# The window attention of a four-layer kernel: score products on two row halves, a 16-bit mask product and value products by halves

**Profiler page.** How to read it: one execution, slowest core, us unless ns; L and a number is a source line. 1 busy time by engine, 2 the same in 40 slices (tenths; PEclk the granted TensorE clock), 3 DMA queues, 4 the chain that set the end, 5 groups by cost and what they waited for, 6 DMA issues and landing times. The chain is left out here.

```text
span 1653.6 us, 35176 instructions
## 1 busy us (share of the span) xinstructions
PE 1547.6 (94%) x11898; PEld 1326.2 (80%) x11898; DVE 959.9 (58%) x2418; ACT 623.4 (38%) x1870; POOL 717.5 (43%) x840
## 2 busy tenths in 40 slices
PE   8999979999999878878599999988999999999998
PEld 6777768888888646777589999975888888888887
DVE  6555525565666596985754454436565555656553
ACT  2333346655555564546411111112333333333331
POOL 3222234444443387973343333225545454444431
PEclk9999979999999999887699999998999999999999
DMA  7677610000000000031432222310000000001000
GB/s 200 124 160 127 111 39 14 14 14 14 13 13 2 17 26 26 27 103 47 171 104 93 69 77 65 74 48 27 26 24 29 19 29 19 29 19 29 23 8 14
DMA packets 91152, 86.33 MB, mean 52 GB/s; under 512 B 11648, under 2 KB 81216, under 8 KB 90656
## 3 DMA queue, kind: packets, MB, share of 16 engines
q1 hardware_dynamic: 69920, 51.46, 13.3%
q0 software_dynamic: 6480, 17.70, 4.0%
q10 hardware_dynamic: 14640, 15.72, 2.7%
HBM read 45.53 MB, written 22.02 MB: 41 GB/s over the span
## 5 line engine op out<-in xcount | busy, mean ns | idle before, releaser
L717 POOL TENSOR_TENSOR probs<-probs,rs 128x384 f32<-128x384 f32 x128 | 105.0, 828 | 189.9 <-DVE rs L899 188.9
L2121 PE MATMUL n_psS<-f_XT,wgu 128*128 128x128 f32 x1536 | 182.3, 275 | 0.9 <-ACT f_XT L2241 0.8
L2121 PEld LDWEIGHTS n_psS<-f_XT,wgu 128*128 128x128 f32 x1536 | 176.6, 192 | 2.0 <-ACT f_XT L2241 1.6
L1779 POOL DMA_INDIRECT XE<-token_rows,held x71 | 71.4, 1006 | 160.5 <-PE e_psX L1798 144.5
L1808 PE MATMUL e_psH<-e_XT,e_W 128*128 128x128 f32 x1136 | 133.0, 275 | 0.8 <-DVE e_W L1880 0.8
L856 ACT ACTIVATE probs<-psS,nm 128x192 f32<-128x192 f32 x256 | 104.3, 419 | 70.8 <-DVE nm L895 64.4
L1808 PEld LDWEIGHTS e_psH<-e_XT,e_W 128*128 128x128 f32 x1136 | 129.8, 192 | 1.0 <-DVE e_W L1880 1.0
L895 DVE TENSOR_REDUCE nm<-psS 128x2 f32<-128x384 f32 x128 | 68.9, 553 | 106.2 <-PE psS L774 89.9
L1818 PE MATMUL e_psY<-w_experts,e_HT 128*128 x568 | 128.4, 379 | 0.0
L1849 ACT ACTIVATE e_HT<-e_psH 128x512 f32<-128x512 f32 x71 | 42.4, 598 | 215.1 <-PE e_psH L1808 215.1
L447 PE MATMUL psKV<-wkv,XT 128*128 128x384 f32 (+1 forms) x384 | 119.2, 460 | 0.8 <-ACT XT L497 0.8
(11 more groups left out here) (289 smaller groups left out, 3390.4 us busy)
## 6 DMA issues: line engine op xcount, KB each, us to landing
KD<-KV SPq DMA_DIRECT2D x256, 66.0 KB, 2.5
expert_out<-YE ACTq DMA_DIRECT2D x35, 256.0 KB, 2.3
w_experts<-in_w ACTq DMA_DIRECT2D x10, 512.0 KB, 4.6
X<-in_x SPq DMA_DIRECT2D x8, 512.0 KB, 6.7
x_turned<-XT SPq DMA_DIRECT2D x32, 128.0 KB, 2.3
XS<-x_turned SPq DMA_DIRECT2D x8, 512.0 KB, 4.0
token_rows<-o_XN SPq DMA_DIRECT2D x32, 128.0 KB, 1.7
out_x<-X SPq DMA_DIRECT2D x32, 128.0 KB
```

The lines of the kernel that those rows point to most:

```text
L717: nc.gpsimd.tensor_tensor(probs[:, b.q % 4, :, :], probs[:, b.q % 4, :, :], bc(rs[:, b.q % 4, :].unsqueeze(2), [P, 2, KEYS]), ALU.mult).th ...
L2121: mm = pe.matmul(bank[:, m * P:(m + 1) * P], wgu[:, h, f:f + P], FT[:, h, :], start=(m == 0 and h == 0), stop=(m == HALF - 1 and h == KC - ...
```

**Old kernel.**

| what | value |
|---|---|
| median of three runs | 1655.4 us (1653.67 to 1656.43) |
| span of the profiled execution | 1653.6 us |
| TensorE busy (PE) | 1547.6 us, 94% |
| VectorE busy (DVE) | 959.9 us, 58% |
| GpSimd busy (POOL) | 717.5 us, 43% |
| ScalarE busy (ACT) | 623.4 us, 38% |
| mean granted TensorE clock | 0.969 |

**Reference program.**

```python
G = sigmoid(einsum('ntd,hed->nhet', X, w_G) + b_G)        # n=8, t=512, d=256; h=8, e=4
A = 1 - minimum(G.sum(axis=1), 1)
gK, gV = einsum('nhet,nhtd->netd', G, K), einsum('nhet,nhtd->netd', G, V)   # d = 64
recK, recV = scans of gK, gV with decay A, behind 32 initial rows
uk, uv = recK[:, :, 1 + t + l], recV[:, :, 1 + t + l]     # l = 0..31
Q = einsum('ntc,hdc->nhtd', X, w_Q)
scores = einsum('nhtd,netld->nhtel', Q, uk) / 8
probs = softmax(scores over (e, l))                        # 128 keys a query
Y = einsum('nhtel,netld->nthd', probs, uv)
X = X + Y @ w_O
```

**Modification.** The scores of the two units of a batch use 64 rows each: unit 0 the keys in Rec on rows 0 to 63, unit 1 a copy of them (K2) on rows 64 to 127, made by DMA. The mask is added by a product of 16-bit numbers of 256 columns for each unit, which opens the columns at the edges of the window. Both batches of a pair share one score tile of two banks; the maxima are one instruction, and the scores of a pair wait for all four exponentials of the pair before. The queries of both units come out on the two row halves, a head at a time, and one instruction of ScalarE stores them. PT is a plain copy; the value products take the unshared blocks by units (64 columns), and the shared block in two row halves. The copy R, the writing of the mask over Rec and the selectors go. The loops are written out for all pairs.

```diff
-        self.window_mask = k.sb(ctx, "window_mask", [P, E0 * 2 * L0])
-        self.QT = [k.sb(ctx, f"QT{r}", [P, T // QUERIES, H0, QUERIES]) for r in range(2)]
+        self.hidden = k.sb(ctx, "w_hidden", [P, 2, 2, QUERIES * E0])
+        self.query = k.sb(ctx, "w_query", [P, P])
+        self.K2 = k.sb(ctx, "K2", [P, 2, WIN, E0])
...
+    def copy_keys(self, sp, t):
+
+        sp.dma_start(self.K2[DK:P, t % 2, :, :], self.k.Rec[0:DK, t, :, :]).then_inc(self.k_copied[t % 2], 16)
...
+                if t in (3 * TS, 4 * TS):
+                    sp.wait_ge(init_set, NB)
+                    sp.wait_ge(scan_done, 2 + (t // TS - 2) * TS)
+                    following.copy_keys(sp, t // TS - 3)
...
-        PT = [k.sb(ctx, f"PT{x}", [P, 2 * (2 * P + QUERIES)]) for x in range(4)]
...
+        PT = [k.sb(ctx, f"PT{x}", [P, 3, P]) for x in range(4)]
...
-        psS = [k.ps(ctx, f"psS{s}", [P, 512])[:, 0:2 * KEYS].rearrange("p (u c) -> p u c", u=2) for s in range(2)]
+        psS = k.ps(ctx, "psS", [P, 2, 512])
-        psO = [k.ps(ctx, f"psO{s}", [P, 512]) for s in range(2)]
+        psO = k.ps(ctx, "psO", [P, 2, 512])
...
+        both = psS[:, :, 0:2 * KEYS].rearrange("p u (i c) -> p u i c", i=2)
...
+                if t >= 2:
+                    sp.wait_ge(s_ready, (t - 1) * IN_T)
+                    w.copy_keys(sp, t)
...
-                    pair, half = part // 2, part % 2
                     for c in range(KC):
-                        mm = pe.matmul(bank[:, 0:T // 2], wq[:, c, pair * P:(pair + 1) * P],
-                                       XS[:, c, half * (T // 2):(half + 1) * (T // 2)], start=(c == 0), stop=(c == KC - 1))
...
+                        tokens = XS[:, c, :].rearrange("p (b u t) -> p b u t", u=2, t=QUERIES)
+                        for u in range(2):
+                            mm = pe.matmul(bank[u * DK:(u + 1) * DK, 0:T // 2], wq[:, c, part * DK:(part + 1) * DK],
+                                           tokens[:, :, u, :], start=(c == 0), stop=(c == KC - 1), skip_group_check=True)
...
-            def scores(b):
-                if b.q == 0:
-                    pe.wait_ge(b_evac, b.t * MADE + MADE + 1)
-                    pe.wait_ge(masked, b.t + 1)
-                pe.wait_ge(e_done, b.g * 2 + 2)
-                pass_gate(k, pe)
+            def scores(p):
+                t, r = p // IN_T, p // IN_T % 2
+                if p % IN_T == 0:
+                    pe.wait_ge(b_evac, t * MADE + MADE)
+                    pe.wait_ge(w.k_copied[r], t // 2 * 16 + 16)
+                if p == 0:
+                    pe.wait_ge(cast, 2)
+                else:
+                    pe.wait_ge(e_done, 4 * p)
                 for u in range(2):
-                    first = b.q * QB + u * QUERIES
-                    mm = pe.matmul(psS[b.q % 2][:, u, :], QT[b.r][:, b.q * 2 + u, :, :].rearrange("d h t -> d (h t)"),
-                                   k.Rec[:, bass.ds(b.t, 1), first:first + SEEN, :].rearrange("d a t e -> d (a t e)"),
-                                   start=(u == 0), stop=(u == 1), skip_group_check=True)
+                    edges = psS[:, u, 0:2 * KEYS].rearrange("p (i e c) -> p i e c", i=2, c=EDGE)[:, :, 0:3:2, :]
+                    pe.matmul(edges, query[u * DK:(u + 1) * DK, :], hidden[u * DK:(u + 1) * DK, :, :, :],
+                              start=True, stop=False, skip_group_check=True)
+                for _, i, q in batches(p):
+                    for u in range(2):
+                        first = q * QB + u * QUERIES
+                        keys = K2[DK:P, r, first:first + SEEN, :] if u else k.Rec[0:DK, t, first:first + SEEN, :]
+                        mm = pe.matmul(psS[:, u, i * KEYS:(i + 1) * KEYS],
+                                       QT[r][u * DK:(u + 1) * DK, q, :, :].rearrange("d h t -> d (h t)"),
+                                       keys.rearrange("d t e -> d (t e)"), start=False, stop=(i == 1), skip_group_check=True)
                 mm.then_inc(s_ready, 1)
 
-            def transposes(b):
-                pe.wait_ge(n_done, b.g + 1)
-                pe.wait_ge(p_evac, b.g + 1)
-                both = probs[:, b.q % 4, :, :].rearrange("p u c -> p (u c)")
-                for n in range(2 * KEYS // P):
-                    mm = pe.transpose(psP[b.q % 2][:, n, :], both[:, n * P:(n + 1) * P], k.ident[:, :])
-                mm.then_inc(p_ready, 1)
-
-            def values(b):
-                pe.wait_ge(p_evac, b.g + 1 + 2)
-                pe.wait_ge(y_evac, b.g + 1)
-                for kt in range(2):
+            def transposes(p):
+                for g, _, _ in batches(p):
+                    pe.wait_ge(n_done, g + 1)
+                    if g >= 2:
+                        pe.wait_ge(p_evac, g - 1)
+                    whole = probs[:, g % 4, :, :].rearrange("p u c -> p (u c)")
+                    for n in range(3):
+                        mm = pe.transpose(psP[g % 2][:, n, :], whole[:, n * P:(n + 1) * P], k.ident[:, :])
+                    mm.then_inc(p_ready, 1)
+
+            def values(p):
+                pe.wait_ge(p_evac, 2 * p + 2)
+                if p >= 1:
+                    pe.wait_ge(y_evac, 2 * p)
+                of = V[p // IN_T % 2]
+                HG = P // 2
+                for g, i, q in batches(p):
+                    for u in range(2):
+                        for hg in range(2):
+                            pe.matmul(psO[hg * HG:(hg + 1) * HG, u, i * HG:(i + 1) * HG], of[:, q + u, :],
+                                      PT[g % 4][:, 2 * u, hg * HG:(hg + 1) * HG], start=(i == 0), stop=False,
+                                      skip_group_check=True)
+                for g, i, q in batches(p):
                     for hg in range(2):
-                        mm = pe.matmul(psO[b.q % 2][hg * DK:(hg + 1) * DK, 0:P], V[b.r][:, b.q + kt, :], PT[b.q % 4][:, (kt * 2 + hg) * P:(kt * 2 + hg + 1) * P],
-                                       start=(kt == 0), stop=(kt == 1), skip_group_check=True)
+                        for u in range(2):
+                            rows = slice(u * HG, (u + 1) * HG)
+                            mm = pe.matmul(psO[hg * HG:(hg + 1) * HG, u, i * HG:(i + 1) * HG], of[rows, q + 1 - u, :],
+                                           PT[g % 4][rows, 1, hg * HG:(hg + 1) * HG], start=False, stop=(i == 1),
+                                           skip_group_check=True)
                 mm.then_inc(o_ready, 1)
...
+            for p in range(PAIRS + LAG - 1):
+                following = p // IN_T + 1
+                if 0 <= p - 3 < PAIRS:
+                    values(p - 3)
+                if p >= LAG and p % 2 == 1:
+                    project((p - LAG) // 2, 1)
+                if following < NB and 2 * (p % IN_T) in made_at:
+                    make(following, order.index(made_at[2 * (p % IN_T)]))
+                if p < PAIRS:
+                    scores(p)
+                if 0 <= p - 1 < PAIRS:
+                    transposes(p - 1)
+                if p >= LAG - 1 and p % 2 == 0:
+                    project((p - LAG + 1) // 2, 0)
+                if following < NB and 2 * (p % IN_T) + 1 in made_at:
+                    make(following, order.index(made_at[2 * (p % IN_T) + 1]))
...
+            def exponentials(p):
+                act.wait_ge(m_ready, p + 1)
+                for g, i, _ in batches(p):
+                    if g >= 4:
+                        act.wait_ge(p_ready, g - 3)
+                    for u in range(2):
+                        nc.scalar.activation(probs[:, g % 4, u, :], both[:, u, i, :], ACT.Exp, bias=nm[:, u, i:i + 1],
+                                             accum_out=sums[:, g % 4, u:u + 1]).then_inc(e_done, 1)
...
+            for p in range(PAIRS + 3):
+                following = p // IN_T + 1
+                if p >= 3:
+                    turned(p - 3)
+                if following < NB and 2 * (p % IN_T) in made_at:
+                    made(following, order.index(made_at[2 * (p % IN_T)]))
+                if p < PAIRS:
+                    exponentials(p)
+                if following < NB and 2 * (p % IN_T) + 1 in made_at:
+                    made(following, order.index(made_at[2 * (p % IN_T) + 1]))
...
+            def maxima(p):
+                dve.wait_ge(s_ready, p + 1)
+                if p >= 1:
+                    dve.wait_ge(e_done, 4 * p)
+                nc.vector.tensor_reduce(nm[:, :, :], both, AX.X, ALU.max, negate=True).then_inc(m_ready, 1)
...
+            def turned(g):
+                dve.wait_ge(p_ready, g + 1)
+                if g >= 4:
+                    dve.wait_ge(o_ready, (g - 4) // 2 + 1)
+                nc.vector.tensor_copy(PT[g % 4][:, :, :], psP[g % 2][:, 0:3, :]).then_inc(p_evac, 1)
...
+            for p in range(PAIRS + LAG - 1):
+                if p < PAIRS:
+                    maxima(p)
+                for i in range(2):
+                    if 0 <= p - 1 < PAIRS:
```

(173 more changed lines are left out.)

64 lines of the change are left out of this document (10 added, 54 removed).

**Estimate beforehand.** TensorE's work was taken to set the window stage's pace, with a psB wait taking part of the saving back. 64 x 0.3 = 19 us there plus 3 us in the opening gave 1633 us, between 1608 and 1657.

**After the run.** The kernel now needs 0.73% more time.

The changed kernel takes 1666.45 us (median of four runs, 1666.09 to 1667.37), against 1655.91 us of the kernel before in the same measurement: a ratio of 1.0073, 95% interval 1.0058 to 1.0087, slower. The profiled execution has a span of 1664.2 us, 10.6 us more than before.

| stretch | before, us | after, us | difference |
|---|---|---|---|
| start to last scan of the recurrence | 217.1 | 221.6 | +4.5 |
| to the first maximum of the scores | 14.2 | 14.4 | +0.2 |
| to the last maximum (64 pairs) | 319.0 | 324.8 | +5.8 |
| to the last copy of results (YT) | 7.9 | 10.2 | +2.3 |
| the stages behind it | 1095.4 | 1093.2 | -2.2 |

A forecast was written before the change was run, and what follows sets the result against it.

The forecast's parts named there:

- 19 us in the window stage: Window stage: 64 pairs of batches fall from 5.0 to 4.7 us each, 64 x 0.3 = 19 us.
- 3 us in its opening: Opening of the window stage: the query copies halve, saving 8 x 0.38 = 3 us.
- this handover: Window stage, scores to next scores through maximum and four exponentials on the single score bank: near 3.8 us, fitting under 4.4.
- average of 4.4 us: Window stage: TensorE alone would need about 4.4 us a pair after the saving of about 0.6 us.
- the second wait: Window stage, six of eight pairs: query or key-value product waits for bank psB behind the exponentials, chain about 4.9 us.
- The forecast of 4.7 us a pair: Window stage: average time per pair with the waits included, 4.7 us instead of 5.0.
- TensorE's saving: Window stage, per pair: score products halve from 1.57 to 0.8 us, mask product adds 0.1 to 0.2; about 0.6 us removed.
- the forecast of no gain: Window stage, eight value products of 1.09 us a pair: half the columns but twice the instructions, no gain, at best 0.3.
- the key copies: Recurrence: they replace a larger load of selectors and should cost nothing.
- the mask writes: GpSimd: the mask writes gone from it lie off the path.
- The other side: Window stage: row halves run in turn, scores keep 1.5 us, mask and psB chain add 0.3 a pair; 1672 us; slower 0.14.

**Why the prediction was wrong.**

The prediction was 1633 us, 22 us faster, by two gains: 19 us in the window stage, from less work on TensorE, and 3 us in its opening. The kernel became 10.5 us slower (1666.45 us, ratio 1.0073, 1.0058 to 1.0087).

**The main cause: idle time of TensorE in every second turn, behind the single score tile.** A turn is the time from one pair's scores to the next pair's. Both batches of a pair now share one score tile, so the next scores wait for the maximum and all four exponentials: 3.84 us from scores to scores in the trace, of which TensorE stood idle 1.09. The turns alternate. A long one (6.49 us) holds a projection and two query products, and there TensorE's work hides the handover. A short one holds neither, and lasts as long as the handover, 3.75 us, or up to 4.60 with a copy and transposes of values behind it. Before the change, with a score tile for each batch, short turns took 3.6 us on the mean, now 4.1, and that is more than the long turns lost (about 0.2). In the stretch 320 to 380 us TensorE was busy 56.39 us; before the change it was 59.98. With one half of the projection moved from the long turn to the short, and nothing else altered, the kernel took 1633.88 us, 32.6 us less (27.5 of it in this stage), TensorE was busy 59.77 of 60 us, and eight turns took 38.5 us instead of 42.4 (before the change 41.0 to 42.3). That this is also the predicted 1633 us is chance: it is another order of work, without the wait that the forecast counted in. With the maximum shortened by 0.40 us the short turns fell by 0.40 us, the long ones by nothing, and the kernel took 1653.3 us.

**The step that failed: averaging unlike turns.** The prediction did see this handover and put it at 3.8 us, which is what the trace has. It then set it against an average of 4.4 us of TensorE's work a pair and concluded that it fits under it. The work does not come in equal turns: a handover of 3.8 us fits under 6.5 us of work and not under a short turn's 2.8 (3.84 less 1.09 of idle time). Time left over in the long turns does not help the short ones. It also placed the second wait, for the bank of query and value products, in six of eight pairs at 4.9 us each; in the trace four of the six are long turns, which hide it, and it lengthens two short ones (4.27 and 4.60 instead of 3.75). The forecast of 4.7 us a pair came out at 5.3 (42.4 over eight).

**A term mis-sized: TensorE's saving.** Scores on two row halves do run side by side: scores with their mask went from 1.30 to 0.86 us a pair, 0.44 saved where about 0.6 was forecast. The forecast started from 1.57 us, the length of the records to the end of the last; the next product starts 1.30 us behind the first (1.41 in the turn that the forecast read). The values went from 1.03 to 0.95, near the forecast of no gain. But the same long turn gave 0.37 us back in the products around them. With no idle time left, eight turns of the rearranged order take 38.5 us, 4.8 a pair, and not 4.4. Before the change a pair took 5.1 to 5.3 us in the middle of the stage (the forecast's 5.0 is the mean of the whole), so the saving was 0.3 to 0.5 and not 0.6. Of what was given back, the column halves of the query products explain a part: made on the whole array, they took 0.15 us off the long turn, all of it from the projections ahead of them. The Trainium skill, "TensorEngine Tiling (Array Packing)", section "Key Properties", says that a change of the tiling mode drains TensorE. These 0.15 us agree with its direction; no run here shows a drain by itself. The rest of the 0.37 us was not isolated.

**A step that was wrong outright: the key copies.** The prediction said that they replace a larger load of selectors in the recurrence and cost nothing. The last scan of the recurrence came 4.5 us later (221.6 against 217.1 us). One tile took 10.2 us instead of 6, TensorE was busy 2.59 us in five, and the clock granted behind that fell to 0.56 in the stretch 110 to 115 us. Cut into quarters, the copies cost about as much (last scan 220.7 us, kernel 1665.3 us) with the clock at 1.00. With the copies issued at the start of the next stage instead, the last scan came at 216.3 us and the kernel took 1661.6 us. Bytes were the wrong measure: two selector loads of 1 MB lengthened two tiles by about 1 us each before the change. The traces show what did count: SyncE issues the nine small transfers of a tile without a gap, 5.8 us of a tile's 5.8 to 6.2. A whole copy took 0.5 us of that and stretched the issue of the next eight transfers from 5.06 us to between 6.66 and 6.93 in every run with whole copies there, together 2.3 us a copy; each of the eight quarters took 0.6 us. Either way that is about 4.6 us, near the 3.5 to 6.8 us by which the last scan came later than without copies. That issue time was the cause is read from the traces and no run tests it alone. Why a copy between partitions stretches the issue behind it, and a load from memory of twice its size hardly (5.11 and 5.39 us), stays open.

**The opening.** Its 3 us were forecast from ScalarE's halved copies; from the last scan to the first maximum it took 14.4 us, before 14.2. ScalarE waits there for TensorE's query products, which take as long as before (1.03 to 1.08 us each at the full clock), so halving its copies shortened nothing.

**What was right.** GpSimd had time to spare with the mask writes and without: at its divisions alone it stood idle 189.9 us before and 235.0 after, nearly all in wait of VectorE's reciprocals. The other side, as the prediction named it (row halves one after the other, 1672 us), was near in time and wrong in mechanism: the halves do overlap. The drain of the last pairs, from the last maximum to the last copy of results, took 10.2 us against 7.9 before; from 565 to 570 us the granted clock was 0.66 in that execution, and in five runs of variants of this kernel, at 1.00, the drain took 8.2 to 8.6 us. So most of these 2.3 us are no part of the change.

**What to carry to other kernels.**

Where the order of an engine's work repeats with a period of two or more turns, compare each turn's work with the dependency chain of that turn, and never their averages: the stage takes the sum of the larger of the two, and work moved from a long turn to a short one can be free. When buffers are merged to make instructions larger, count what the merged wait adds to the chain. A transfer set among small ones that others wait for is priced by what it takes from the engine that issues them, for itself and for what it holds up, and not by its bytes alone; look whether that engine has a gap, and put the copy where a later wait hides it.

**What the runs showed of the hardware.**

Two 32-bit products of 64 rows on the two row halves overlapped: records of 323 ns on either half start together, and four pairs of them took 0.74 us behind a mask of 0.12, where four products on all rows had taken 1.30. A copy of 544 KB between partitions landed in 4.6 to 6.6 us in the kernel after; two of them, whole, cost the recurrence 3.5 to 6.8 us over four profiles (last scan at 219.8 to 223.1 us against 216.3), and in quarters 4.4 (220.7). SyncE took 0.5 to 0.6 us to issue any transfer there, of 66 KB, 136 KB or 544 KB, and the eight transfers behind a whole copy took it 1.6 to 1.9 us longer. In the kernel after, TensorE stood idle 2.4 us between 105 and 110 us, and the mean granted clock from 110 to 115 us was 0.56, between its two levels of 2.4 and 1.2 GHz and near the lower; with the copies in quarters, where it was busy 4.90 and 4.63 us in these two stretches, the clock was 1.00. An idle stretch did not always bring the clock down: with the maximum taken over half the columns (and whole copies) TensorE was busy 2.79 us from 105 to 110, and the clock from there to 115 us stayed at 1.00.
